# A second graph aggregation by gathered rows, remade as a dense product of link counts

**Profile.** One profiled execution on the slowest core, in us unless ns is written; L12 is line 12 of the kernel. 1 busy time (PEld: TensorE's weight loads), 2 busy tenths in 40 slices (PEclk: granted clock), 3 DMA queues, 4 the chain that ended last, 5 costly groups with the idle time before them and its releaser, 6 DMA issues.

```text
span 1659.5 us, 33650 instructions
## 1 busy us (share of the span) xinstructions
PE 1529.6 (92%) x8866; PEld 1349.7 (81%) x8867; DVE 1087.6 (66%) x2338; ACT 527.9 (32%) x635; POOL 933.1 (56%) x738
## 2 busy tenths in 40 slices
PE   0899879999999999999999999999999939799998
PEld 0577669999999999999999989999999939655554
DVE  9899846666666666666665565565565532388887
ACT  7578323433343333333333432333332302000000
POOL 0110346666666566666666676776676550377764
PEclk9999989999999999999999999999999969899999
DMA  8611368888878887888788888888888751489997
GB/s 224 167 40 35 92 195 202 206 219 229 206 202 229 223 204 200 234 217 208 201 237 212 209 210 248 207 205 249 225 207 244 164 121 55 159 304 306 320 310 260
DMA packets 103485, 339.64 MB, mean 205 GB/s; under 512 B 19576, under 2 KB 21487, under 8 KB 103450
## 3 DMA queue, kind: packets, MB, share of 16 engines
q0 software_dynamic: 63136, 229.68, 54.8%
q1 hardware_dynamic: 37495, 105.55, 19.1%
q10 hardware_dynamic: 2819, 4.01, 0.9%
HBM read 269.38 MB, written 73.63 MB: 207 GB/s over the span
## 4 chain that ended last, share of the span: by engine, by line
PE 62%; DMA 17%; DVE 9%; issue 5%; POOL 4%; ACT 1%; DVEq 1%; ACTq 0%; SPq 0%; POOLq 0%
PE psY L1162 13%; PE psY L1164 12%; PE psY L1163 12%; DMA node_sums<-y_out,sum_row 11%; PE psT L1266 8%; PE psY L1329 7%; PE psT L1329 3%; DMA w_raw<-xw_rows,idx_xw 2%; PE psY L1208 2%; PE psT L1252 2%; DVE oh_c L929 1%; POOL invbuf L468 1%; DVE oh_hi L921 1%; DMA h_gathered_too<-h_rows,idx_src 1%; POOL h_gathered L460 1%
## 5 line engine op out<-in xcount | busy, mean ns | idle before, releaser
L1162 PE MATMUL psY<-w_ring,a_hi 128*128 (+1 forms) x1752 | 611.6, 349 | 0.0
L1164 PE MATMUL psY<-w_ring,a_lo 128*128 (+1 forms) x1752 | 589.2, 336 | 0.0
L1163 PE MATMUL psY<-w_ring,a_hi 128*128 (+1 forms) x1752 | 588.7, 336 | 0.0
L473 POOL DMA_INDIRECT node_sums<-y_out,sum_row x136 | 230.0, 1691 | 237.8 <-DVE sum_row L1042 168.4
L1162 PEld LDWEIGHTS psY<-w_ring,a_hi 128*128 128x128 f32 (+1 forms) x1752 | 332.3, 190 | 0.0
L1163 PEld LDWEIGHTS psY<-w_ring,a_hi 128*128 128x128 f32 (+1 forms) x1752 | 330.8, 189 | 0.0
L1164 PEld LDWEIGHTS psY<-w_ring,a_lo 128*128 128x128 f32 (+1 forms) x1752 | 329.5, 188 | 0.0
L678 ACT ACTIVATE y_out<-psY,invbuf 128x768 f32<-128x768 f32 x136 | 122.5, 901 | 625.9 <-PE psY L1164 406.9
L1058 DVE TENSOR_TENSOR a_lo<-psT,a_hi 128x768 fp32r<-128x768 f32 x137 | 130.9, 955 | 215.6 <-ACT a_hi L662 213.8
L520 POOL DMA_INDIRECT w_raw<-xw_rows,idx_xw x162 | 153.2, 946 | 138.7 <-DMA xw_rows<-acc 76.8
L1266 PE MATMUL psT<-same_dst,h_gathered 128*128 128x128 f32 x1644 | 213.8, 280 | 15.3 <-DVE same_dst L1028 8.8
(11 more groups left out here) (228 smaller groups left out, 1400.4 us busy)
## 6 DMA issues: line engine op xcount, KB each, us to landing
w_raw<-in_L_gnn_W_rel_dram SPq DMA_DIRECT2D x34, 2304.0 KB
node_sums<-in_L_gnn_b_rgcn_dram SPq DMA_DIRECT2D x1, 3750.0 KB
x_nodes<-in_x_dram SPq DMA_DIRECT2D x5, 672.0 KB
h_rows<-h_gathered ACTq DMA_DIRECT2D x10, 336.0 KB
xw_rows<-acc SPq DMA_DIRECT2D x10, 336.0 KB
out_dram<-acc SPq DMA_DIRECT2D x10, 336.0 KB
acc<-node_sums SPq DMA_DIRECT2D x4, 672.0 KB
w_raw<-xw_rows,idx_xw POOLq DMA_INDIRECT x162, 4.5
```

What stands on the lines that cost most here:

```text
L473: nc.gpsimd.indirect_dma_start(sum_dram, bass.IndirectOffsetOnAxis(sum_row[u][:, 0:1], 0), ysb[u][:, :], None, compute_op=ALU.add).then_in ...
L1162: mm(o, hi, w_hi(c, h), start=(c == 0), stop=False)
L1163: mm(o, hi, w_lo(c, h), start=False, stop=False)
L1164: last = mm(o, lo, w_hi(c, h), start=False, stop=(c == KC - 1))
```

**Starting point.**

- median of 3 runs: 1662.22 us (1657.37 to 1663.66)
- profiled execution: 1661.28 us, span 1659.5 us
- TensorE busy: 1529.6 us (92%)
- VectorE busy: 1087.6 us (66%)
- ScalarE busy: 527.9 us (32%)
- GpSimd busy: 933.1 us (56%)
- DMA: 339.64 MB, mean 205 GB/s
- 1334 to 1346 us: TensorE busy 0.00 us
- 1372 to 1440 us: TensorE busy 59.39 us, DMA 77 GB/s
- 1455 to 1645 us: TensorE busy 185.94, VectorE 165.15, GpSimd 134.36 us, DMA 311 GB/s

**Computes.**

```python
h = jnp.maximum(_layernorm(x), 0.0)
...
h1 = jnp.einsum('rni,rio->no', mean, W_rel) + h @ W_root + b_rgcn   # first layer, mean of messages per relation
xw = h1 @ W_gcn
deg = jax.ops.segment_sum(ones, dst, num_segments=n) + 1.0
dinv = jax.lax.rsqrt(deg)
norm = dinv[src] * dinv[dst]
out = jax.ops.segment_sum(xw[src] * norm[:, None], dst, num_segments=n)   # second aggregation
out = out + xw * (dinv * dinv)[:, None]
return x + out + b_gcn
```

**Modification.** The edges are sorted into 20 groups, by block of the source node and half of the destination nodes, in place of 10. Each pair of 128-edge tiles is a "grain" (98 of them). For a grain VectorE makes one-hot matrices of the sources (125 wide used) and of the destinations (626 wide), TensorE adds their product to running counts in PSUM, and ScalarE copies the running counts into the snapshot of the grain's group; a later copy overwrites an earlier one. Sixteen grains stand ahead of the second layer's first transpose, the rest between its matmuls. The counts of links of a block are differences of two snapshots. These counts and the rows xw, both kept on chip, are split in a high rounded part and the rest, and each of 10 destination blocks is 10 x 2 x 3 matmuls. b_gcn is added to x by ten indirect DMAs inside the message loop. The rows are no longer stored to DRAM or gathered. The diff, cut to its core:

```diff
-    G = R + NB
+    HN = N // 2
+    HW = HN + 1
+    NQ = 2 * NB
+    G = R + NQ
+    GRAIN = 2 * P
+    GRAINS = (E + NQ * GRAIN) // GRAIN
+    GAP = 16
+    PER_BLOCK = -(-(GRAINS - GAP) // (NB - 1))
-    U = 6
-    AGG_TILES = -(-((E + NB * (P - 1)) // P) // U) * U
+    AGG_TILES = 2 * GRAINS
...
+        def grains_of(b):
+            lo, hi = (min(GRAINS, GAP + PER_BLOCK * n) for n in (b, b + 1))
+            return range(lo, hi)
+        def slots(b):
+            todo = grains_of(b)
+            return [range(todo.start + len(todo) * i // (2 * KC), todo.start + len(todo) * (i + 1) // (2 * KC))
+                    for i in range(2 * KC)]
...
 # sync
-                    sp.dma_start(xw_dram[b * ND + lo:b * ND + hi, :], acc[lo:hi, slot_of(b), :]).then_inc(s_xwst, 16)
...
-                    sp.dma_start(out[b * ND + lo:b * ND + hi, :], acc[lo:hi, b, :]).then_inc(s_out, 16)
+                    sp.dma_start(out[b * ND + lo:b * ND + hi, :], xt[lo:hi, b, :]).then_inc(s_out, 16)
 # gpsimd
+            def add_bias(b):
+                nc.gpsimd.indirect_dma_start(
+                    xt[:, b, :], None, b_gcn.rearrange("(o d) -> o d", o=1),
+                    bass.IndirectOffsetOnAxis(zero_row[:, 0:1], 0), compute_op=ALU.add).then_inc(s_xb, 16)
...
             for j in range(SURE_PAIRS):
                 pair(j)
+                if 4 <= j < 4 + NB:
+                    add_bias(j - 4)
...
-            for b in range(NB):
-                nc.gpsimd.tensor_tensor(xt[:, b, :], xt[:, b, :], bgcn, ALU.add).then_inc(s_xb, 1)
-            def gather_rows(w, u):
-                nc.gpsimd.indirect_dma_start(
-                    rows6[:, u, :], None, xw_dram,
-                    bass.IndirectOffsetOnAxis(idx_xw[:, w:w + 1], 0)).then_inc(s_g6[u], 16)
...
 # scalar
+            def snapshot(j):
+                group = group_of(act, j)
+                act.wait_ge(s_counted, j + 1)
+                nc.scalar.copy(snaps[:, bass.ds(group + 1, 1), :].rearrange("p o (h n) -> p (o h) n", h=2),
+                               psT[0][0:ND, :].rearrange("p (h n) -> p h n", h=2)[:, :, 0:HW // 2]).then_inc(s_snap, 1)
...
+            for j in range(GAP):
+                snapshot(j)
+            gcn_hi(0)
+            for b in range(NB):
+                todo = grains_of(b)
+                for j in todo[:len(todo) // 2]:
+                    snapshot(j)
                 if b:
                     gcn_out(b - 1)
+                if b + 1 < NB:
+                    gcn_hi(b + 1)
+                for j in todo[len(todo) // 2:]:
+                    snapshot(j)
+            def links_part(b):
+                act.wait_ge(s_links, b + 1)
+                if b >= 2:
+                    act.wait_ge(s_linked, b - 1)
+                nc.scalar.copy(links_hi[b % 2][:, :, :], links[:, :, :]).then_inc(s_lhi, 1)
+            def xw_part(b):
+                act.wait_ge(s_xw, b + 1)
+                nc.scalar.copy(xw_hi[:, b, :], acc[:, slot_of(b), :]).then_inc(s_xhi, 1)
...
 # vector, preparation
+            def link_group():
+                step(V.tensor_scalar(pos_i[:, 1, :], src_f[:, :], float(RECIPROCAL), None, ALU.mult))
...
+                V.scalar_tensor_tensor(blk_h[:, :], lead[:, :], float(NB), hi2_f[:, :], ALU.mult, ALU.add)
...
-            sum_groups(scan3, scan3, R, NB, pos_f[:, 1, :])
+            sum_groups(scan3, scan3, R, NQ, pos_f[:, 1, :])
...
 # vector, after the message loop
+            def grain(j):
+                u = j % 2
+                if j >= 2:
+                    dve.wait_ge(s_counted, j - 1)
+                for i in range(2):
+                    V.tensor_scalar(hot_src[u][:, i, :], iota_h[:, 0:P], src_at[:, 2 * j + i:2 * j + i + 1], None,
+                                    ALU.is_equal)
+                    last = V.tensor_scalar(hot_dst[u][:, i, :], iota_d[:, :], dst_at[:, 2 * j + i:2 * j + i + 1], None,
+                                           ALU.is_equal)
+                last.then_inc(s_grain, 1)
...
+            for j in range(GAP):
+                grain(j)
+            dve.wait_ge(s_xb, 16 * NB)
+            gcn_lo(0)
+            for b in range(NB):
+                todo = grains_of(b)
+                for j in todo[:len(todo) // 2]:
+                    grain(j)
+                if b:
+                    sums_start(b - 1)
+                if b + 1 < NB:
+                    gcn_lo(b + 1)
+                for j in todo[len(todo) // 2:]:
+                    grain(j)
+            dve.wait_ge(s_snap0, 1)
+            dve.wait_ge(s_snap, GRAINS)
+            node_links(0)
+            node_links(1)
...
+            for b in range(NB):
+                result(b)
+                if b + 2 < NB:
+                    node_links(b + 2)
 # tensor
+            def grain(j):
+                pe.wait_ge(s_grain, j + 1)
+                if j:
+                    pe.wait_ge(s_snap, j)
+                for i in range(2):
+                    for h in range(2):
+                        last = mm(psT[0][0:ND, h * BANK:h * BANK + HW // 2], hot_src[j % 2][:, i, 0:ND],
+                                  hot_dst[j % 2][:, i, h * (HW // 2):(h + 1) * (HW // 2)], start=j == 0 and i == 0,
+                                  stop=False, skip_group_check=True)
+                last.then_inc(s_counted, 1)
+            def gcn_product(b):
...
+                        mm(o, hi, hi_w(c, h), start=(c == 0), stop=False)
+                        mm(o, hi, lo_w(c, h), start=False, stop=False)
+                        last = mm(o, lo, hi_w(c, h), start=False, stop=(c == KC - 1))
+                        if not (h == 1 and c == KC - 1):
+                            for j in places[h * KC + c]:
+                                grain(j)
...
+            for b in range(NB):
+                pe.wait_ge(s_llo, b + 1)
...
+                for k in range(NB):
+                    if b == 0:
+                        pe.wait_ge(s_xlo, k + 1)
+                    for h in range(2):
...
+                        mm(o, links_hi[b % 2][:, k, :], xw_hi[:, k, cols], start=k == 0, stop=False, skip_group_check=True)
+                        mm(o, links_hi[b % 2][:, k, :], xw_lo[:, slot_of(k), cols], start=False, stop=False,
+                           skip_group_check=True)
+                        last = mm(o, links_lo[b % 2][:, k, :], xw_hi[:, k, cols], start=False, stop=k == NB - 1,
+                                  skip_group_check=True)
+                last.then_inc(s_linked, 1)
```

More of the change, by code:

```diff
@@ L55, in relational_gnn_kernel @@
     BANK = 512
-    G = R + NB
+    HN = N // 2
[6 more added lines that the diff above has]
+    PER_BLOCK = -(-(GRAINS - GAP) // (NB - 1))
+    assert HW % 2 == 0 and HN % ND == 0 and NQ <= R
     MSG_TILES = (E + R * P) // P
-    U = 6
-    AGG_TILES = -(-((E + NB * (P - 1)) // P) // U) * U
-    TW = 194
+    AGG_TILES = 2 * GRAINS
+    TW = 198
     assert MSG_TILES % 2 == 0 and max(MSG_TILES, AGG_TILES) < TW
-    assert MSG_TILES * P + ET < 1 << 15
+    assert max(MSG_TILES, AGG_TILES) * P + ET < 1 << 15
     LAYERS = R + 1
@@ L80, in relational_gnn_kernel @@
     assert 2 * SURE_PAIRS * P < E // 2 + 2 * P and 2 * SURE_PAIRS <= MSG_TILES
-    AGG_GROUPS = AGG_TILES // U
-    SURE_GROUPS = -(-E // (U * P))
-    LAYER, BLK, TOTAL, END = range(4)
+    LAYER, BLK, TOTAL = range(3)
     h_dram = nc.dram_tensor("h_rows", (N + P, D), f32, kind="Internal").ap()
@@ L126, in relational_gnn_kernel @@
         wraw = nc.alloc_sbuf_tensor_at("w_raw", [P, KC, D], f32, offset=ring_at + 16 * WN)
-        rows6 = wraw
+        ring_end = ring_at + 16 * WN
+        snaps = nc.alloc_sbuf_tensor_at("snapshots", [ND, NQ + 1, HW], i16, offset=ring_at)
+        links_at = ring_at + -(-2 * (NQ + 1) * HW // 32) * 32
+        links_hi = [nc.alloc_sbuf_tensor_at(f"links_hi{u}", [ND, NB, ND], f32r, offset=links_at + 5024 * u)
+                    for u in range(2)]
+        assert 4 * N <= 5024 and links_at + 2 * 5024 <= ring_at + 8 * WN
+        links_lo = [nc.alloc_sbuf_tensor_at(f"links_lo{u}", [ND, NB, ND], f32r, offset=ring_end + 5024 * u)
+                    for u in range(2)]
+        links = nc.alloc_sbuf_tensor_at("links", [ND, NB, ND], f32, offset=ring_end + 2 * 5024)
+        xw_hi = nc.alloc_sbuf_tensor_at("xw_hi", [ND, NB, D], f32r, offset=ring_at + 8 * WN)
+        hot_dst = [nc.alloc_sbuf_tensor_at(f"hot_dst{u}", [P, 2, HW], f16, offset=ring_end + 2528 * u) for u in range(2)]
+        hot_src = [nc.alloc_sbuf_tensor_at(f"hot_src{u}", [P, 2, P], f16, offset=ring_end + 2 * 2528 + 4 * P * u)
+                   for u in range(2)]
         xt = sb("x_nodes", [ND, NB, D], f32)
@@ L183, in relational_gnn_kernel @@
         invbuf = [sb(f"invbuf{u}", [P, 1], f32) for u in range(2)]
-        selector = [sb(f"selector{u}", [P, P], f32) for u in range(3)]
+        zeros = sb("zeros", [P, P], f32)
         psT = [ctx.enter_context(nc.psum_tensor(f"psT{u}", [P, 2 * BANK], f32)) for u in range(2)]
@@ L254, in relational_gnn_kernel @@
```

(196 more changed lines are left out.)

108 lines of the change are left out of this document (41 added, 67 removed).

**Estimate beforehand.** TensorE's path after the message loop was to bound the kernel: grains to 1355 us, blocks to 1523, then 16, handover 4, dense product 104, store 5: 1652; plus preparation 10 and loop 4: 1666 us, range 1630 to 1702.

**Effect.** Change in run time: +5.4%.

The changed kernel takes 1750.97 us in the median of 4 runs (1747.94 to 1753.72) against 1662.79 us for the kernel before beside it: a ratio of 1.0537, 95% interval 1.0509 to 1.0566. The prediction was 1666 us with 1702 at most. The profiled execution took 1747.94 us, its span is 1746.1 us.

The account below looks back on a forecast made before the run.

Parts of the forecast that it names:

- the dense product: After the link counts: 10 blocks of 60 matmuls at a spacing of 0.17 us, 104 us on the path.
- The preparation: Before the message loop: ten more groups lengthen the 14.8 us scan by 3.4 and add small VectorE steps, together about 10 us.
- the wider tables: In the message loop: wider link tables were to cost TensorE about 4 us.
- The step that failed first: Message loop: about 4 us more for TensorE, from wider link tables; no cost was named for adding b_gcn.
- The second step: Behind the message loop: the first 16 grains fill TensorE's idle gap, from 1328 to 1355 us.
- The third: Link counts: each grain waits for the previous ScalarE snapshot; matmuls 0.7 us, snapshot 0.7, about 1.57 us a grain, one-hots hidden.
- Blocks and handover: Second layer's product with the other grains: about 21 us each for blocks 0 to 7, the last two 16, handover 4.
- the last two blocks and the handover: End of the second layer's product, before the dense matmuls: 16 us for the last two blocks, 4 for the handover.
- the loss in the middle of each block: Blocks 0 to 7: halfway VectorE has no one-hots in hand, so TensorE waits some 3.5 us.
- the end: After the last message product's successors: dense matmuls 104 us, then result and store 5 us.

**Why the prediction was wrong.**

The kernel became 88 us slower, a ratio of 1.0537, where 1666 us and close to a draw had been forecast. Two causes of like size were measured: the adds of b_gcn placed in the message loop, about 43 us (with them behind the loop the ratio fell to 1.0277), and a stage of link counts that holds up TensorE longer than the dense product gives back, 36 us. The preparation is 4.6 us longer in the traced execution; the few that remain are the wider tables, the gap behind the loop (1.4 us) and the scatter of the runs.

**The step that failed first: the message loop was taken to lose 4 us.** The forecast counted the wider link tables there and put the ten indirect DMAs that add b_gcn at nothing, without a word on them. GpSimd issues each for 2.0 to 3.7 us ahead of the next tile's gathers, and its 375 KB land 10.4 to 13.9 us later; the gathers behind it in GpSimd's queue come late (a median of 9.7 us after their issue for 6.0), and with them the merge, the split and the product. Over these tiles the chain that ended last ran through TensorE alone in the kernel before; in the kernel after it runs through the landing of the gathers and of the tiles' sums and through GpSimd, where issuing the adds is 19.4 us of 200. TensorE was busy 172 us instead of 198 between 304 and 504 us, and the kernel fell 45 us back between tiles 12 and 32, about 4.5 us for each add. With the same ten adds put behind the loop the kernel took 1709.77 us (1.0277 of the kernel before), and the loop ran nearly as before (TensorE busy 198.65 us of 200). With the adds in the loop but reading 125 different rows it took 1747.98 us: the one shared row is not the reason. Whether the issue, the order in the queue or the accumulating write weighs most was not separated; the DMA engines were not fuller (a busy share of 0.74 for 0.83). The wider tables, priced at 4 us, were near that: with the adds away the loop lost under 2 us up to its eightieth tile and 3.4 by its end.

The page of the profile lists a single queue of this kind, with 54,336 packets. The Trainium skill's page "DMA: Bandwidth & Descriptors", section "SWDGE vs HWDGE vs iDMA", says that only one queue is allocated for transfers whose descriptors GpSimd writes; this trace agrees, by that one queue.

**The second step: the first sixteen grains were to fill an idle gap of TensorE.** The gap was read as TensorE waiting for the sums, and VectorE, which must make the one-hots, was silently taken as free. VectorE was not: it, TensorE and ScalarE each stepped through 27 rounds of the loop whose tiles do not exist, and the profile calls that "issue". The first grain began 20.5 us after the last product. With these rounds cut away it began after 1.7 us and the kernel took 1733.11 us in place of 1750.97. The sign was in the trace of before: VectorE's first instruction behind the loop had an idle time of 19.5 us put down to "issue". That row, and the one at the same place in the kernel after:

```profile
1345.44 10.08 DVE L1099 TENSOR_TENSOR degree<-degree_kept,dinv 125x10 f32<-125x10 f32 x1 [19.52 <-issue]
...
1395.63 0.32 DVE L1121 MEMSET snapshots<- 125x313 uint32 x1 [20.61 <-issue]
```

Cutting 27 rounds took 18.8 us from the gap, 0.70 us a round with its tests and register work. The Trainium skill's page "Advanced Engine Details and Errata", section "Control Flow Timing", gives about 108 ns for a compare-and-branch; an estimate of one to a round by that page, 3 us, falls far short here, and the measurement decides.

**The third: the ring's size.** The mechanism was named rightly: the next grain waits for the snapshot, and VectorE is out of one-hots in the middle of each block. A grain was sized at 1.57 us. At the full clock it is 1.69; in the sixteen grains that stand alone it is 2.24, because the granted clock is 0.50, that is 1.2 GHz, while TensorE works 20.4 us of 34.9. Cutting the gap ahead of them from 20.5 to 1.7 us did not keep the clock up: it fell from the third grain on, so the long gap is not what holds it down, the ring goes on at half clock by itself. The sixteen took 35 us, not 25. Blocks and handover took 203 us, not 188: a block took 22.1 us against "about 21" (whose named terms, ten grains of 1.57 and a stall of 3.5, give only 19.2), the last two blocks and the handover about 26 against 20. In each block the granted clock falls to 0.50 again behind the wait for one-hots, in the first of them from 1450.8 to 1454.1 us, and comes back to 1.00. With every second snapshot left out (some link groups then lack their counts), VectorE's work unchanged, the stage shrank by 53.7 us and the kernel to 1700.6 us, which shows that the snapshots between the grains set its pace; 21.4 of the 53.7 us are the same matmuls done at a higher clock.

**What was right:** the dense product (104 us forecast, 107 measured) and the loss in the middle of each block (3.5 us forecast; TensorE's waits for one-hots, less the 20.5 us ahead of the first grain, come to 27.8 us in nine waits, 3.1 each). The preparation was priced at 10 us and cost 4.6 in the traced execution; over the runs of the new preparation, the first message tile came 1.0 to 4.9 us behind the traced kernel before.

In sum, against the forecast, the loop added 40.5 us, the stretch from the last message product to the dense product 43 us (19 gap, 10 the sixteen grains, most of it their clock, 15 blocks and handover), the end 2.5, and the preparation gave 5.4 back: 81 us, for 1746.1 - 1666 = 80.1.

The two faults do not simply add up. With the adds behind the loop and the skipped rounds gone the kernel took 1701.23 us (1.0217 of the kernel before), not the 1692 that the two gains give together: the grains start earlier, and then VectorE waits for the last add, 26.6 us in the execution traced, which was the longest of five (1713.72 us). The adds need a place where neither the gathers nor the second layer wait for them; none was tried. With every second snapshot left out as well, one run took 1662.61 us, level with 1662.95 us for the kernel before; 33.7 us of it are TensorE behind the same add. Whether the aggregation by link counts would win with the adds hidden and all snapshots kept was not run. An estimate from the traced execution of the kernel with both edits says no: its 1713.72 us less TensorE's 23.2 us behind the add are about 1690, still some 27 above the kernel before.

**What to carry to other kernels.**

A transfer put on an engine with idle time (GpSimd was busy 130 us of 200 here) is not free: look at what stands behind it in the same queue and whether a loop at 99% TensorE waits for that. Before work is put into a gap, look at what holds the engines that must feed it; "issue" ahead of the first instruction behind a loop can be the loop's own empty rounds. A ring of two engines with short work turns at the sum of both and of the handovers (0.72 and 0.68 us in a turn of 1.69 here), and TensorE's part of it must be priced at the clock that such thin work is granted.

**What the runs showed of the hardware.**

- Grains alone, with TensorE busy 20.4 us of 34.9, ran at a granted clock of 0.50 (1.2 GHz) throughout; four matmuls of 313 columns took 1.29 us there and 0.72 at the full clock. Coming straight from a loop at full clock, the ring kept it for two grains.
- An empty round of a loop with a test cost about 0.70 us (18.8 us for 27, cut on TensorE, VectorE and ScalarE together and read from TensorE's wait for VectorE).
- An add of 125 rows of 3 KB into the on-chip memory held up a loop of gathers by about 4.5 us, issue by GpSimd included, whether all rows were one or each its own; ten of them in a row beside the loading of the sums were landing for up to 29 us.
